# Dropping two same-engine waits in a selective scan and moving its D-term matmuls behind the block

## The edit

`op` gets a flag that leaves out the wait for the previous instruction of the same engine. It is set for ScalarE's dA and for VectorE's multiply by B, in all steps of a block but its first. The four matmuls that add x times D (the D term) move from the block's first state to its end, behind the next block's first two delta matmuls, and get a semaphore of their own, `tys`, for which VectorE now waits before it reads the banks.

```diff
--- before.py
+++ after.py
@@ -53,12 +53,12 @@
             self.counts[name] = 0
         return self.sems[name]
 
-    def op(self, eng, opfn, sem=None, dma=False):
+    def op(self, eng, opfn, sem=None, dma=False, nowait=False):
         if eng in self.AUTOE and not dma:
             idx = self.auto[eng] + 1
             self.auto[eng] = idx
             a = self.autosem[eng]
-            if idx > 1:
+            if idx > 1 and not nowait:
                 self.ops[eng].append(lambda e, a=a, v=idx - 1: e.wait_ge(a, v))
             if sem is not None:
                 cn = self.canon(sem)
@@ -679,7 +679,7 @@
             banks = {0: (pb[4], pb[5]), 1: (pb[6], pb[7])}
             for pi, k in enumerate(dts):
                 if dtb >= 2 and pi == 0:
-                    E.wait("vector", "tns", 32 * (dtb - 1))
+                    E.wait("vector", "tys", (dtb - 1) * 2)
                 E.op("vector", lambda e, pi=pi, k=k, dtb=dtb: e.tensor_scalar_mul(
                     mpool[:, 4608 + (dtb % 2) * 256 + pi * P:
                            4608 + (dtb % 2) * 256 + (pi + 1) * P],
@@ -702,14 +702,16 @@
                         E.wait("scalar", "vh", step - 2)
                     E.op("scalar", lambda e, k=k, ni=ni, dab=dab, pi=pi: e.activation(
                         dab, deltaf[:, pi * TW:(pi + 1) * TW], AF.Exp,
-                        scale=acols[:, k * NST + ni:k * NST + ni + 1]), sem="sdA")
+                        scale=acols[:, k * NST + ni:k * NST + ni + 1]), sem="sdA",
+                        nowait=(step % 32 != 0))
                     dxoff = _dxt0 if pi == 0 else _dxt1
                     if ni % 4 == 0 and pi == 0:
                         E.wait("vector", f"dBq{g % 2}", 16 * (g // 2 + 1))
                     boff = (g % 2) * 4 * TW + (ni % 4) * TW
                     E.op("vector", lambda e, dxoff=dxoff, boff=boff: e.tensor_tensor(
                         U[:, _bu:_bu + TW], U[:, dxoff:dxoff + TW],
-                        vecs[:, boff:boff + TW], ALU.mult), sem="vbu")
+                        vecs[:, boff:boff + TW], ALU.mult), sem="vbu",
+                        nowait=(step % 32 != 0))
                     vbu_cnt += 1
                     E.wait("vector", "sdA", step + 1)
                     E.op("vector", lambda e, dab=dab: e.tensor_tensor_scan(
@@ -733,23 +735,23 @@
                     b0, b1 = banks[pi]
                     E.op("tensor", lambda e, woff=woff, ni=ni, b0=b0: e.matmul(
                         b0[:, 0:512], ident[:], U[:, woff:woff + 512],
-                        start=(ni == 0), stop=(ni == NST - 1)))
+                        start=(ni == 0), stop=False))
                     E.op("tensor", lambda e, woff=woff, ni=ni, b1=b1: e.matmul(
                         b1[:, 0:512], ident[:], U[:, woff + 512:woff + 1024],
-                        start=(ni == 0), stop=(ni == NST - 1)), sem="tns")
-                    if ni == 0:
-                        E.wait("tensor", "vdg", E.val("vdg"))
-                        dg = mpool[:, 4608 + (dtb % 2) * 256 + pi * P:
-                                   4608 + (dtb % 2) * 256 + (pi + 1) * P]
-                        E.op("tensor", lambda e, b0=b0, dg=dg, k=k: e.matmul(
-                            b0[:, 0:512], dg, xlnt(k, WU, 512),
-                            start=False, stop=False))
-                        E.op("tensor", lambda e, b1=b1, dg=dg, k=k: e.matmul(
-                            b1[:, 0:512], dg, xlnt(k, WU + 512, 512),
-                            start=False, stop=False))
+                        start=(ni == 0), stop=False), sem="tns")
                     if ni == 15 and pi == 1 and dtb < 7:
                         emit_td(dtb + 1, hi=2)
-            E.wait("vector", "tns", 32 * (dtb + 1))
+            E.wait("tensor", "vdg", E.val("vdg"))
+            for pi, k in enumerate(dts):
+                b0, b1 = banks[pi]
+                dg = mpool[:, 4608 + (dtb % 2) * 256 + pi * P:
+                           4608 + (dtb % 2) * 256 + (pi + 1) * P]
+                E.op("tensor", lambda e, b0=b0, dg=dg, k=k: e.matmul(
+                    b0[:, 0:512], dg, xlnt(k, WU, 512), start=False, stop=True))
+                E.op("tensor", lambda e, b1=b1, dg=dg, k=k: e.matmul(
+                    b1[:, 0:512], dg, xlnt(k, WU + 512, 512),
+                    start=False, stop=True), sem="tys")
+            E.wait("vector", "tys")
             for pi, k in enumerate(dts):
                 b0, b1 = banks[pi]
                 E.op("vector", lambda e, k=k, b0=b0: e.scalar_tensor_tensor(
```

## The program it belongs to

```python
# x: (2, 4096, 2048), N = 16 states, rank R = 128
xz = jnp.einsum('btd,rd->btr', x, W_xproj)
delta_r, B_mat, C_mat = xz[..., :r], xz[..., r:r + n], xz[..., r + n:]
delta = jax.nn.softplus(jnp.einsum('btr,dr->btd', delta_r, W_dt) + b_dt)
A = -jnp.exp(A_log)
dA = jnp.exp(delta[..., None] * A)
Bu = delta[..., None] * B_mat[:, :, None, :] * x[..., None]
def step(h, inp):
    dA_t, Bu_t, C_t = inp
    h = dA_t * h + Bu_t
    y = jnp.sum(h * C_t[:, None, :], axis=-1)
    return (h, y)
y = scan(step)            # over the 4096 tokens
return y + x * D_param
```

## The kernel as it stood

| | before |
|---|---|
| time, median of 3 runs | 2183.51 us (2182.24 to 2188.34) |
| the profiled execution | 2184.59 us |
| its span, slowest core | 2183.0 us (cores 2153.9 to 2183.0) |
| DVE (VectorE) busy | 1357.2 us, 62% |
| PE (TensorE matmul) busy | 1014.9 us, 46% |
| ACT (ScalarE) busy | 510.9 us, 23% |
| share of the chain that ended last | DVE 56%, PE 24%, DMA 6%, issue 6%, ACT 5% |

### One profiled run, no edit

The page is one execution under the profiler, slowest core; times in us unless marked ns, Lnnn a source line. Parts: engine busy times, 40 slices in busy tenths (PEclk is TensorE's granted clock), DMA queues, the critical chain, the costliest instruction groups (busy, mean ns, idle before and its releaser), DMA issues.

```text
span 2183.0 us, 14537 instructions; the slowest of 8 cores (2153.9 to 2183.0 us)
## 1 busy us (share of the span) xinstructions
PE 1014.9 (46%) x3834; PEld 335.1 (15%) x3834; DVE 1357.2 (62%) x1413; ACT 510.9 (23%) x517; POOL 173.4 (8%) x249
## 2 busy tenths in 40 slices
PE   3385799993322222222222222222222234858999
PEld 1032244441100000000000000000000000312443
DVE  2711411136499899898898998998988986032111
ACT  3012200031222322322323223223223231121000
POOL 0010011110000000000000000000000000100111
PEclk9587599995655555555555555555555556967999
DMA  8054056650212121212121121211221120622886
GB/s 204 0 49 39 2 58 59 60 50 0 70 50 81 49 76 54 69 62 76 49 62 63 54 82 49 76 54 54 76 77 49 54 25 0 60 27 38 107 114 99
DMA packets 159263, 129.75 MB, mean 59 GB/s; under 512 B 142304, under 2 KB 142560, under 8 KB 155088
## 3 DMA queue, kind: packets, MB, share of 16 engines
q0 software_dynamic: 151536, 110.33, 27.8%
q1 hardware_dynamic: 7648, 18.50, 2.7%
HBM read 155.09 MB, written 8.46 MB: 75 GB/s over the span
## 4 chain that ended last, share of the span: by engine, by line
DVE 56%; PE 24%; DMA 6%; issue 6%; ACT 5%; DVEq 1%; SPq 1%; POOL 0%; ACTq 0%; POOLq 0%
DVE U L715 30%; PE pb L532 10%; DVE U L710 9%; DVE U L728 8%; PE pb L536 4%; PE pb L373 3%; DVE xln L331 2%; DVE xln L328 2%; DMA wbufB<-A_lhsT 2%; DMA ubufA<-Bf_T 2%; ACT mpool L669 1%; DVEq L62 1%; DVE mpool L461 1%; ACT mpool L666 1%; ACT sqr L270 1%
## 5 line engine op out<-in xcount | busy, mean ns | idle before, releaser
L734 PE MATMUL pb<-U,identS 128*128 128x512 bf16 x256 | 149.7, 585 | 880.7 <-DVE U L728 880.7
L715 DVE TENSOR_TENSOR_SCAN U<-U 128x1152 bf16<-128x1152 bf16 x171 | 437.5, 2558 | 18.4 <-DVE U L710 0.9
L703 ACT ACTIVATE U<-mpool,acols 128x1152 bf16<-128x1152 f32 x171 | 214.7, 1255 | 472.7 <-DVE U L715 471.3
L544 DVE SCALAR_TENSOR_TENSOR x<-pb,x 128x512 f32<-128x512 f32 (+1 forms) x80 | 48.9, 611 | 352.6 <-PE pb L539 352.6
L715 DVE TENSOR_TENSOR_SCAN U<-wbufD,U 128x1152 bf16<-128x1152 bf16 x85 | 217.4, 2558 | 9.5 <-DVE U L710 0.9
L710 DVE TENSOR_TENSOR U<-U,vecs 128x1152 bf16<-128x1152 bf16 x256 | 194.1, 758 | 27.1 <-DMA vecs<-rowsD 0.6
L734 PEld LDWEIGHTS pb<-U,identS 128*128 128x128 bf16 x256 | 26.7, 104 | 1099.0 <-issue 1099.0
L737 PE MATMUL pb<-U,identS 128*128 128x512 bf16 x256 | 161.8, 632 | 0.0
L703 ACT ACTIVATE wbufD<-mpool,acols 128x1152 bf16<-128x1152 f32 x85 | 106.7, 1255 | 233.3 <-DVE U L715 232.6
L532 PE MATMUL pb<-xln,wbufC 128*128 128x512 bf16 (+1 forms) x640 | 130.3, 358 | 10.9 <-DMA ubufA<-Bf_T 5.9
L532 PE MATMUL pb<-xln,wbufD 128*128 128x512 bf16 (+1 forms) x640 | 124.5, 347 | 1.9 <-DMA ubufB<-Bf_T 1.6
(11 more groups left out here) (99 smaller groups left out, 1152.6 us busy)
## 6 DMA issues: line engine op xcount, KB each, us to landing
vecs<-rowsD POOLq DMA_DIRECT2D x32, 1152.0 KB, 6.3
xbr<-rowsD POOLq DMA_DIRECT2D x64, 288.0 KB, 3.6
sqr<-rowsD POOLq DMA_DIRECT2D x64, 288.0 KB, 6.0
x<-x_fm SPq DMA_DIRECT2D x8, 1152.0 KB, 19.8
wbufC<-W_T POOLq DMA_DIRECT2D x16, 512.0 KB, 8.8
wbufD<-W_T POOLq DMA_DIRECT2D x16, 512.0 KB, 9.3
out_fm<-x SPq DMA_DIRECT2D x16, 512.0 KB, 3.1
wbufA<-A_lhsT POOLq DMA_DIRECT2D x8, 512.0 KB, 7.2
```

The costliest lines, as they stand in the source:

```text
L544: e.scalar_tensor_tensor(xt(j, c0, n), bank[:, 0:n], 0.5, xt(j, c0, n), ALU.mult, ALU.add), sem="vres_" + tag)
L703: E.op("scalar", lambda e, k=k, ni=ni, dab=dab, pi=pi: e.activation(dab, deltaf[:, pi * TW:(pi + 1) * TW], AF.Exp, scale=acols[:, k * NST ...
L715: E.op("vector", lambda e, dab=dab: e.tensor_tensor_scan(U[:, _hh:_hh + TW], dab, U[:, _bu:_bu + TW], 0.0, ALU.mult, ALU.add), sem="vh")
L734: E.op("tensor", lambda e, woff=woff, ni=ni, b0=b0: e.matmul(b0[:, 0:512], ident[:], U[:, woff:woff + 512], start=(ni == 0), stop=(ni == N ...
```

## Forecast, written ahead of the run

VectorE was taken to bound the scan stage, its three instructions per step running back to back. Dropped waits gave -26 to -32 us and the last block +2, so near 2157 us, range 2140 to 2172.

## Measured

The kernel now needs 2.3% less time.

| | before | after |
|---|---|---|
| time, median of 10 runs each | 2187.55 us (2182.24 to 2198.05) | 2138.38 us (2131.06 to 2178.73) |
| ratio after to before, 95% interval | | 0.977 [0.9748, 0.9793] |
| the profiled execution | 2184.59 us | 2140.84 us |
| its span, slowest core | 2183.0 us, core 5 | 2139.1 us, core 6 |

Faster by 49.2 us (45 to 55 by the interval); 2157 us was forecast, with 2140 as the lower end of the range.

The account below looks back on a forecast made before the run.

Parts of the forecast that it names:

- the price of the wait: Scan stage, VectorE's multiply by B: most of the 106 ns idle before it goes in 248 steps, 26 us.
- a fixed part: VectorE's multiplies: by estimate some 170 ns of each 758 is fixed, and some could run under the predecessor's tail.
- the 2 us for the last block: End of the last block: no softplus wait shelters the moved D-term matmuls, so about 2 us is lost.
- seven of eight block ends would lose nothing: Block ends: read-out starts about 3 us later, but VectorE's products still end before ScalarE's softplus at 888.17.
- ScalarE's dropped waits would give nothing: Scan stage: the same waits go from ScalarE, which is off the path, for a gain of nothing.
- The strongest way to the other side: Scan stage: successors do not move up, D-term matmuls exposed at eight blocks, 8 x 3 us, 2208 us; slower 0.05.

## Looking back

### Why the direction was right and the size too small

The main cause: in the scan stage VectorE ran three instructions per step back to back, each held until its predecessor had signalled its end, and one of the three (the multiply by B) does not need its predecessor's result. With that wait dropped alone, in 248 of 256 steps, the kernel took 2130.85 us against 2183.45 us, ratio 0.9769 [0.9732, 0.9805]; the full change had 0.977 [0.9748, 0.9793]. A step of VectorE went from 4.32 to 4.13 us. In the full change VectorE's idle time before the multiply fell by 26.3 us and its busy time by 22.8 us, together 49.1 us, which accounts for the 49.2 us measured.

- **The term that was mis-sized is the price of the wait.** The prediction took the idle time the profile shows in front of the multiply, 106 ns, as the price: 26 us, with up to 6 us more. It did see that some 170 ns of each instruction looked like a fixed part that could run under a predecessor's tail, but in its sum credited that with 6 us / 248 = 24 ns at most, and gave no row for so small a share. The multiply came forward by the gap of 106 ns and by some 80 ns more, into the recorded end of its predecessor. So dropping the wait was worth 0.20 us per step (with the multiply's record 7 ns shorter), not 0.11 to 0.13: 49 us where the sum had 26 to 32. With the 2 us for the last block the forecast was a drop of 24 to 30 us, and 49.2 us was measured; in absolute time that put the result 19 us below the 2157 us forecast and 1.6 us outside the range. That it fell so near the range's end is in part luck: over ten runs the kernel before measured 2187.55 us, 4 us above the 2183.51 us from which the forecast started.
- **What costs is being held until the predecessor has signalled its end, not the wait as an instruction.** With all waits kept, but this one set on the scan two instructions back, the kernel took 2131.54 us, ratio 0.9755 [0.972, 0.979], with the same 4.13 us period as without the wait and as many instructions as before (14537). What VectorE does in the 80 ns of overlap, no run here shows.
- **That seven of eight block ends would lose nothing by the moved D-term matmuls held.** The four D-term matmuls made the read-out start 2.6 us later (an idle time of 3.89 in place of 1.33 us), and the products behind it waited that much less for ScalarE's softplus: 12.28 us from the last multiply by C to the next block's first multiply by B, before 12.29. With the move alone the time was 0.9991 [0.997, 1.0011] of before, and VectorE's waits at the block ends grew by 1.7 us in sum. About 2 us at the last block had been forecast; in the full change its read-out came 1.71 us later.
- **That ScalarE's dropped waits would give nothing held.** Dropped alone they gave a ratio of 1.001 [0.9983, 1.0036]; ScalarE idles 472.8 us for VectorE's scans in front of these instructions in any case.
- **The strongest way to the other side, a slower kernel of 2208 us, needed both** that the multiply would not move up and that the moved matmuls would lie bare at all eight block ends. Neither happened.

The overlap has a counterpart in the Trainium skill, "Perfetto Trace Analysis", section "Optimizing Scalar/DVE Operations": it gives about 60 ns of data-access overhead per VectorE instruction on SBUF as engine-busy time, and says that the profiled latency is about twice this because the write-acknowledgement half overlaps with the next instruction. The traces here agree in kind, with about 80 ns of overlap once nothing holds the successor, and show that a wait on the predecessor takes it away (0.11 us of gap instead); that it is the write acknowledgement that overlaps, no run here shows.

The Trainium skill, "VectorE: DVE Perf Modes", section "The DRAIN you can't avoid", reports that chained copies took the same time with a semaphore after each as with one after the last, and also that a next operation which is not held starts earlier. The traces here agree with the second, since the multiply started some 80 ns before its predecessor's record ended once it was not held. Of the first no run here shows anything: the semaphore signals stayed in every run, and only the wait on the instruction just before was dropped or set on an older one.

### What to carry to other kernels

Where the engine that bounds the kernel waits for its own previous instruction, look for the instructions that do not need what that one wrote: drop that wait, or set it on the instruction that is really needed, which gave the same gain here. Price it from the predecessor's tail as well as from the gap, since idle time in the profile shows the gap alone (0.106 of the 0.20 us); an estimate for the tail is the fixed part that two sizes of an instruction give, here some 170 ns (758 ns at 1152 columns, 692 at 1024), of which some 80 ns came free. Work moved behind the last step of a block can be free when another engine's wait follows there; read the two idle times as one sum.

### What the runs had of the unexpected

Two VectorE instructions with no wait between them overlap in the records by some 80 ns: the multiply by C, of 1024 columns, lasts 692 ns, and the multiply by B behind it starts 610 ns after its start. The successor's own record hardly changes (751 ns against 758), so it is a shift and not a stretched instruction. And a wait that was long met cost nothing measurable: the two kernels that differ in 248 such waits took 2130.85 us without and 2131.54 us with them, both with 4.13 us from scan to scan.
